# TensorE's work of a slot in fewer groups: two in the first layer's edge loop, one in the third's

### Which function is being tuned?

```python
h = relu(layernorm(x)); x = x + L0(h)   # max over the edges of a destination
h = relu(layernorm(x)); x = x + L1(h)   # two mean-SAGE steps, 64 -> 128 -> 64
h = relu(layernorm(x)); x = x + L2(h)   # mean of an MLP of (node row, edge attributes)
h = relu(layernorm(x)); x = x + L3(h)   # sum of the source rows over each destination
# L0, each edge:   relu([x_dst, x_src - x_dst] @ W1 + b1) @ W2 + b2, then segment_max over dst
# L2, each edge:   relu([x_src, e] @ W1 + b1) @ W2 + b2, then mean over dst, then an MLP on nodes
```

### What does the change do?

In the first layer's loop TensorE's slot becomes two groups. The first is the messages of the slot before and all eight products of the adjacency, with one increment (`l0_built`, now one in a slot). The second is the turned pairs, the turned scan of two slots before and the next expansion, with one increment (`l0_preT`); all its waits stand ahead of it. The other engines wait on these two: the scan on the first, the join, the one-hot rows, the ReLU and the copy of the turned scan on the second. In the third layer's loop the sum of two slots before now stands ahead of the attributes' product, and the two have one increment (`l2_pre`). What is computed stays the same.

```diff
             def evac0(n, b, s, pair):
-                act.wait_ge(S("l0_built"), n * 2 + pair + 1)
+                act.wait_ge(S("l0_built"), n + 1)
...
-            def relu0(m, s):
-                act.wait_ge(S("l0_preT"), m + 1)
+            def relu0(m, s, ahead=1):          # ahead=2 in the first layer's loop
+                act.wait_ge(S("l0_preT"), m + ahead)
                 if not isinstance(m, int) or m >= 2:
-                    act.wait_ge(S("l0_msg"), m - 1)
+                    if ahead > 1:
+                        act.wait_ge(S("l0_built"), m)
+                    else:
+                        act.wait_ge(S("l0_msg"), m - 1)
...
             def join0(n, s, b):
-                dve.wait_ge(S("l0_pre"), n + 1)
-                if not isinstance(n, int) or n >= 2:
-                    dve.wait_ge(S("l0_preT"), n - 1)
+                dve.wait_ge(S("l0_preT"), n + 1)
...
-            def scan0(m, s, b):
-                dve.wait_ge(S("l0_msg"), m + 1)
+            def scan0(m, s, b, general=True):
+                if general:
+                    dve.wait_ge(S("l0_msg"), m + 1)
+                else:                           # the first layer's loop
+                    dve.wait_ge(S("l0_built"), m + 2)
...
             def add_even(m, s):
-                    dve.wait_ge(S("l2_sum"), m + 1)
+                    dve.wait_ge(S("l2_pre"), m + 3)
...
+            def msg_and_build0(n, s):
+                known = isinstance(n, int)
+                if not known or 1 <= n <= EVEN:
+                    pe.wait_ge(S("l0_relu"), n)
+                    if not known or n >= 2:
+                        pe.wait_ge(S("l0_scan"), n - 1)
+                    msg0(n - 1, (s - 1) % SLOTS)
+                pe.wait_ge(S("l0_hot"), n + 1)
+                if not known or n >= 1:
+                    pe.wait_ge(S("l0_evac"), n * 2)
+                for g in range(SLOT_G):
+                    at = (g % 2) * GROUP_COLS
+                    ins = mm(ps[:, 4 + g // 2, at:at + HOT], ADJ["oh_low"][:, s % 2, g, :], ADJ["oh_hot"][:, s % 2, g, :],
+                             start=True, stop=True)
+                ins.then_inc(S("l0_built"), 1)
+
+            def turns_and_expand0(b, s):
+                n = b * DEPTH + s
+                known = isinstance(n, int)
+                if not known or n < EVEN:
+                    pe.wait_ge(S("l0_joined"), n + 1)
+                if not known or n >= 1:
+                    pe.wait_ge(S("l0_relu"), min(n, EVEN) if known else n)
+                if not known or n >= 2:
+                    pe.wait_ge(S("l0_scan"), n - 1)
+                if not known or n >= 3:
+                    pe.wait_ge(S("l0_turned"), n - 2)
+                pe.sem_inc(S("pe_begun"), 1)
+                if not known or n < EVEN:
+                    ins = pairs0(n, s)
+                if not known or n >= 2:
+                    ins = turn0(n - 2, s % 2)
+                if not known or n + 1 < EVEN:
+                    ins = expand0(n + 1, (s + 1) % DEPTH, b + (s + 1) // DEPTH)
+                ins.then_inc(S("l0_preT"), 1)
...
             def slot0(b, s):
-                n = b * DEPTH + s
-                known = isinstance(n, int)
-                if not known or 1 <= n <= EVEN:
-                    msg0(n - 1, (s - 1) % SLOTS)
-                build0(n, s, 0)
-                if not known or n < EVEN:
-                    pairs0(n, s)
-                if not known or n + 1 < EVEN:
-                    expand0(n + 1, (s + 1) % DEPTH, b + (s + 1) // DEPTH)
-                build0(n, s, 1)
-                if not known or n >= 2:
-                    turn0(n - 2, s % 2, min(n + 1, EVEN) if known else n + 1)
+                msg_and_build0(b * DEPTH + s, s)
+                turns_and_expand0(b, s)
...
+                def sum_and_pre(n, s, i):       # the third layer's loop
+                    if not isinstance(n, int) or n >= 2:
+                        ins = sum_even(n - 2, (s - 2) % SLOTS)
+                    if not isinstance(n, int) or n < EVEN:
+                        ins = pre_even(n, s, i)
+                    ins.then_inc(S("l2_pre"), 1)
...
                     for s in range(SLOTS):
-                        pre2(i * SLOTS + s, s, i, 1)
-                        sum_even(i * SLOTS + (s - 2), (s - 2) % SLOTS)
+                        sum_and_pre(i * SLOTS + s, s, i)
```

More of the change, by code:

```diff
@@ L523, in p_windows @@
                 if not isinstance(n, int) or n >= DEPTH:
-                    sp.wait_ge(S("l0_pre"), n - (DEPTH - 1))
+                    sp.wait_ge(S("l0_preT"), n - (DEPTH - 1))
                 for h in range(2):
@@ L927, in evac0, with turned0 @@
                                built[:, :, 0:HOT].rearrange("p g (h j) -> p g h j", j=GROUP)).then_inc(S("l0_evac"), 1)
-            def relu0(m, s):
-                act.wait_ge(S("l0_preT"), m + 1)
+            def relu0(m, s, ahead=1):
+                act.wait_ge(S("l0_preT"), m + ahead)
                 if not isinstance(m, int) or m >= 2:
-                    act.wait_ge(S("l0_msg"), m - 1)
+                    if ahead > 1:
+                        act.wait_ge(S("l0_built"), m)
+                    else:
+                        act.wait_ge(S("l0_msg"), m - 1)
                 nc.scalar.activation(L0E["pre"][:, s % 2, :], ps[:, 1, 0:PAIRS_E], ACT.Relu).then_inc(S("l0_relu"), 1)
-            def turned0(m, s, done):
-                act.wait_ge(S("l0_turn"), m + 1)
+            def turned0(m, s, done, general=True):
+                if general:
+                    act.wait_ge(S("l0_turn"), m + 1)
+                else:
+                    act.wait_ge(S("l0_preT"), m + 4)
                 if not isinstance(m, int) or m >= SLOTS:
@@ L950, in slot0 @@
                 if real:
-                    relu0(n, s % SLOTS)
+                    relu0(n, s % SLOTS, 2)
                 evac0(n, b, s, 1)
                 if not isinstance(n, int) or n >= 2:
-                    turned0(n - 2, (s - 2) % SLOTS, b * 2 + (s - 2) // SLOTS)
+                    turned0(n - 2, (s - 2) % SLOTS, b * 2 + (s - 2) // SLOTS, False)
             def slot_p(b, s):
@@ L1400, in ohT0 @@
                 if not isinstance(n, int) or n >= 2:
-                    dve.wait_ge(S("l0_pre"), n - 1)
+                    dve.wait_ge(S("l0_preT"), n - 1)
                 vec.tensor_scalar(L0E["ohT"][:, s % 2, :].rearrange("p (h e) -> p h e", h=2),
@@ L1417, in join0 @@
                                   rows0[:, s, :, :].rearrange("p (h j) f -> p h j f", h=2), ALU.add).then_inc(S("l0_joined"), 1)
-            def scan0(m, s, b):
-                dve.wait_ge(S("l0_msg"), m + 1)
+            def scan0(m, s, b, general=True):
+                if general:
+                    dve.wait_ge(S("l0_msg"), m + 1)
+                else:
+                    dve.wait_ge(S("l0_built"), m + 2)
                 dve.wait_ge(S(f"l0_mask{s // SLOTS}"), b * 32 + 32)
-                if not isinstance(m, int) or m >= 2:
+                if general and (not isinstance(m, int) or m >= 2):
                     dve.wait_ge(S("l0_turn"), m - 1)
@@ L1438, in low0 @@
                 if not isinstance(n1, int) or n1 >= 2:
-                    dve.wait_ge(S("l0_built"), n1 * 2 - 2)
+                    dve.wait_ge(S("l0_built"), n1 - 1)
                 one_hots0(b, s, ADJ["oh_low"], GRP["low"], GROUP_COLS, PART)
@@ L1455, in slot0 @@
                 if not isinstance(m, int) or 0 <= m < EVEN:
-                    scan0(m, (s - 1) % DEPTH, b + (s - 1) // DEPTH)
+                    scan0(m, (s - 1) % DEPTH, b + (s - 1) // DEPTH, False)
                 if not isinstance(n, int) or n + 1 < ROUNDS * DEPTH:
@@ L2167, in expand0, with msg0 @@
                                  L0E["win"][:, s, k // 2, piece * D:(piece + 1) * D], start=piece == 0, stop=piece == 2)
-                ins.then_inc(S("l0_pre"), 1)
+                return ins
             def pairs0(m, s):
+                for j in range(SLOT // 2):
+                    ins = nc.tensor.transpose(ps[:, 1, j * PART:(j + 1) * PART],
+                                              L0E["joined"][:, s % 2, j * PART:(j + 1) * PART], ident[:, :])
+                return ins
+            def msg0(m, s):
+                return mm(ps[:, 2, 0:PAIRS_E], w_msg[:, :], L0E["pre"][:, s % 2, :], start=True, stop=True)
@@ new lines, in turn0 @@
+            def turn0(m, s):
+                for j in range(SLOT // 2):
+                    ins = nc.tensor.transpose(ps[:, 1, PAIRS_E + j * PART:PAIRS_E + (j + 1) * PART],
+                                              L0E["scan"][:, s % 2, j * PART:(j + 1) * PART], ident[:, :])
+                return ins
+            def msg_and_build0(n, s):
[13 more added lines that the diff above has]
+                ins.then_inc(S("l0_built"), 1)
@@ new lines, in slot0, with msg_p, turn_p @@
+            def slot0(b, s):
+                msg_and_build0(b * DEPTH + s, s)
+                turns_and_expand0(b, s)
+            def msg_p(m, s):
```

(61 more changed lines are left out.)

### What did one profiled run look like?

One profiled execution on the slowest core, in us unless ns is written; L12 is line 12 of the kernel. 1 busy time (PEld: TensorE's weight loads), 2 busy tenths in 40 slices (PEclk: granted clock), 3 DMA queues, 4 the chain that ended last, 5 costly groups with the idle time before them and its releaser, 6 DMA issues.

```text
span 12939.9 us, 217125 instructions
## 1 busy us (share of the span) xinstructions
PE 8498.5 (66%) x63586; PEld 7266.8 (56%) x63586; DVE 6149.8 (48%) x13020; ACT 2633.0 (20%) x6078; POOL 6080.9 (47%) x6411
## 2 busy tenths in 40 slices
PE   3454454444444445439999976677777777777778
PEld 3333333333333333328999975566666666666667
DVE  6555555556555665552012223444444444444445
ACT  2333333333333333320000001111111111111110
POOL 3555555555555555550000035555555555555553
PEclk8666666666666666669999975677767666766667
DMA  3444444444444444448999952333333333333346
GB/s 95 141 140 139 136 135 138 140 139 125 140 139 137 136 136 140 140 139 319 360 347 378 378 201 52 86 107 111 111 109 111 110 109 111 110 110 110 110 112 194
DMA packets 1111610, 1998.90 MB, mean 154 GB/s; under 512 B 424418, under 2 KB 833696, under 8 KB 1062577
## 3 DMA queue, kind: packets, MB, share of 16 engines
q1 hardware_dynamic: 879006, 1667.53, 38.3%
q0 software_dynamic: 205584, 317.44, 10.7%
q10 hardware_dynamic: 26626, 9.63, 0.3%
HBM read 1557.17 MB, written 436.69 MB: 154 GB/s over the span
## 4 chain that ended last, share of the span: by engine, by line
PE 36%; another core or an unknown queue 23%; issue 21%; DVE 13%; DVEq 3%; ACT 1%; DMA 1%; ACTq 0%; POOL 0%; SPq 0%; POOLq 0%
PE ps L2328 12%; PE ps L2492 4%; PE ps L2514 4%; PE ps L2206 4%; PE ps L2436 4%; DVE oh_hot L1432 3%; DVE oh L1311 2%; PE ps L2166 2%; PE ps L2178 2%; PE ps L2186 2%; DVE big L1427 1%; DVE l_part L1921 1%; PE ps L2195 1%; DVE big L1889 1%
## 5 line engine op out<-in xcount | busy, mean ns | idle before, releaser
L758 POOL DMA_INDIRECT rows<-q_table,idx x3125 | 2953.9, 945 | 2562.0 <-ACT idx L910 1596.0
L835 POOL DMA_INDIRECT rows<-r_table,idx x3128 | 2966.0, 948 | 2227.8 <-ACT idx L866 1312.6
L926 ACT CAST xh<-ps 128x784 f32 (+1 forms) x1568 | 1301.1, 830 | 3095.5 <-remote 1963.1
L2492 PE MATMUL ps<-act,oh 128*128 128x128 f32 x6256 | 1409.0, 385 | 733.6 <-issue 345.9
L1728 DVE TENSOR_TENSOR act<-ps,rows 128x512 f32<-128x512 f32 x782 | 539.1, 689 | 2759.8 <-remote 2241.8
L2492 PEld LDWEIGHTS ps<-act,oh 128*128 128x128 f32 x6256 | 1175.5, 276 | 918.7 <-issue 496.5
L2195 PE MATMUL ps<-ident,big 128*128 128x128 f32 x1564 | 471.1, 401 | 1856.4 <-issue 1855.0
L2328 PE MATMUL ps<-big,ring 128*128 128x192 bf16 x18144 | 1581.9, 246 | 12.8 <-DMA ring<-adjacency 12.3
L2328 PEld LDWEIGHTS ps<-big,ring 128*128 128x128 bf16 x18144 | 1549.5, 98 | 22.9 <-DMA ring<-adjacency 13.0
L2436 PE MATMUL ps<-w_e,ea 32*128 32x128 f32 x6256 | 1314.8, 356 | 269.2 <-issue 260.2
L2514 PE MATMUL ps<-big 128*128 (+1 forms) x8764 | 1260.6, 310 | 298.4 <-issue 275.9
(11 more groups left out here) (276 smaller groups left out, 8252.3 us busy)
## 6 DMA issues: line engine op xcount, KB each, us to landing
ring<-adjacency SPq DMA_DIRECT2D x202, 1792.0 KB
big<-adjacency SPq DMA_DIRECT2D x626, 448.0 KB, 7.8
ring<-adjacency SPq DMA_DIRECT2D x188, 1344.0 KB
adjacency<-xh SPq DMA_DIRECT2D x196, 896.0 KB
adjacency<-xh SPq DMA_DIRECT2D x196, 672.0 KB
rel_row<-edge_rel SPq DMA_DIRECT2D x391, 256.0 KB
scan_table<-big SPq DMA_DIRECT2D x391, 256.0 KB
big<-p_table SPq DMA_DIRECT2D x1564, 48.0 KB
```

The lines of the kernel that those rows point to most:

```text
L758: nc.gpsimd.indirect_dma_start(out=rows0[:, s, k, :], out_offset=None, in_=q_table, in_offset=bass.IndirectOffsetOnAxis(idx[:, s, k:k + 1] ...
L835: nc.gpsimd.indirect_dma_start(out=rows[:, s, k, :], out_offset=None, in_=r_table, in_offset=bass.IndirectOffsetOnAxis(idx[:, s, k:k + 1], ...
L926: nc.scalar.copy(adj_out[:, bass.ds(b % 2, 1), :, at:at + HALF_G * GROUP].rearrange("p o h (g j) -> p g (o h) j", j=GROUP), built[:, :, 0: ...
L2492: ins = mm(ps[:, 4 + s % 2, 0:HID], L2E["oh"][:, s, k, :], L2E["act"][:, s, k, :], start=k == 0, stop=k == SLOT - 1)
```

### How fast was the old version?

| what | number |
| --- | --- |
| time, median of 3 runs (lowest, highest) | 10005.22 us (10004.78, 10007.91) |
| span of the profiled execution | 12939.9 us |
| busy in it: PE, PEld, DVE | 8498.5, 7266.8, 6149.8 us |
| busy in it: ACT, POOL | 2633.0, 6080.9 us |
| 400 to 5800 us (first layer's loop): PE busy, granted clock | 2620.49 us, 0.66 |
| 7000 to 12600 us (mostly the third's loop): PE busy, granted clock | 4314.39 us, 0.71 |
| one copy of the adjacency out of PSUM (L926), mean | 830 ns |
| third layer's loop, PE busy: L2436, L2492, L2514 | 1314.8, 1409.0, 1260.6 us |

### What was predicted before the run?

GpSimd's gathers were taken as the bound: 7,689 us for 6,253 gathers plus 2,316 us outside both loops gives 10,005 us. The change's effects summed to zero, so the forecast was 10,005 us, range 9,920 to 10,130 us.

### Faster or slower?

New time over old: 1.0047, so close to no change.

| | before | after |
| --- | --- | --- |
| time, median of 4 runs (lowest, highest) | 10006.56 us (10004.78, 10008.97) | 10053.77 us (10046.57, 10057.07) |
| ratio to before, 95% interval | | 1.0047 (1.0035 to 1.0059) |
| span of the profiled execution | 12939.9 us | 10055.2 us |
| that execution's own time | none on record | 10057.07 us |

The changed kernel is slower by 47 us, 0.47%. The two profiles can't be subtracted: the one of before was taken in an execution 29% longer than its timed runs, the one of after in an execution as long as its timed runs. Of the kernel before there is no profile at its true speed, so the runs further down stand in for it. These are lines of the page of after: the span, the busy times, and the granted clock in 40 slices.

A forecast was written before the change was run, and what follows sets the result against it.

The forecast's parts named there:

- The bound: First and third layers' loops: GpSimd's gathers set the pace, 1.23 us each, 4.92 us a slot.
- The 1.23: Both loops: us per gather, from 10,005 less 2,316 us outside the loops, leaving 7,689 us for 6,253 gathers.
- the long waits of TensorE: Profile of the kernel before: TensorE's long waits would be mostly the profiler's own.
- The first layer's ring: First layer's loop: new serial ring of 5.0 us plus some 0.4 at slow clock, 4.3 at mean clock, below 4.92.
- The step that failed: Third layer's loop: TensorE 5.1 us a slot at 0.7 clock; join behind the sum costs little while a unit fills the gap.
- its own bound of 4.92: Both loops: us a slot that the gathers take, about what gather and gap need back to back.
- The named way to slower: Both loops: a quarter of slots at low clock, ring 0.5 to 0.8 us over gathers, about 250 us, 10,255 in all; slower: 0.28.
- the range: Whole kernel: predicted time between 9,920 and 10,130 us.
- the likeliest case: Whole kernel: time within 0.2% of before, predicted 10,005 us, chance 0.48.

### Why was the prediction wrong?

**The bound was right, its numbers less so.** The prediction said that both loops run at the pace of GpSimd's gathers, about 1.23 us each. It is 1.250 us: 3,125 gathers of the first layer in 3906.4 us. The 1.23 was what was left after 2,316 us for the time outside both loops, and that came from a profile that was 29% too long. In the changed kernel's profile it is 10055.2 - 3906.4 - 3962.6 = 2186 us. The two add up to the time of before whatever the split, so that the sum comes out doesn't bear out the 1.23. The prediction put the long waits of TensorE in that profile down to the profiler. They belonged to that one execution: a kernel with the first layer's six pieces untouched was profiled at a span of 10051.8 us.

**The first layer's ring was harmless, as said.** A ring is a chain of waits that comes back to where it began, and a slot can't be shorter than it. The prediction put the new serial ring (products, pairs, scan, expansion, ReLU, copy) at 5.4 us a slot at the slow clock and 4.3 us at the mean one, and let it pass under 4.92. Scaled to the clock of 0.66 its own rows give about 4.5 and not 4.3. A turn at the slow clock takes about 4.5 us, and with the first layer's part alone the kernel took 10005.86 us, 1.0001 of before.

**The step that failed** is the one on the third layer: that the join behind the sum costs little while a unit fills the gap, with TensorE's work taken at a clock of 0.7 for the whole loop. That step put TensorE at 5.1 us a slot, over its own bound of 4.92, without a word on it; on the changed kernel's page the same three groups (L2523, L2531, L2554) take 1168.5 + 1165.5 + 1034.8 us, 4.3 us a slot. The work did fit. What didn't fit was the ring that the new order makes, which was named and not summed, though the first layer's was. Summed by the changed kernel's rows it is join and add 1.26 to 1.38 us with their hand-overs, sum 2.08, attributes' product 2.04: 5.4 to 5.5 us against 5.0 of gathers. And the loop was averaged over slots with different limits. The last layer's units begin only in the 97th slot. In the 96 slots ahead of it no unit fills the gap, TensorE's clock is 0.50, and there the loop loses: these slots take 529.5 us, against 481.6 with the old third loop, 48 us. The next 104 slots give 7 back, the last 581 lose 4, and the third layer's gathers take 44 us longer in all.

**The main cause** is the new order, not the merged increment. In the third layer's loop the attributes' product for the next join now stands behind a sum that must wait for the add of two sums before, and that add stands on VectorE right behind the last join. So join, add, sum, product and join follow one another in every slot. Put the product ahead of the sum again and keep one increment: 10005.94 us, beside 10005.43 of the kernel before. Keep the new order and give each its increment: 10050.47 us. Keep order and increment and give the sums four PSUM banks in that stretch, so that the wait for the near add goes: 10013.14 us, at the same low clock. The order, the wait for the near add and the low clock make the loss together: with any one of them taken away, all or most of it is gone.

**The clock made the ring too long.** TensorE was granted 0.50, the 1.2 of 1.2 and 2.4 GHz, in the stretch without units. In 485 us of it TensorE stood idle 116 us ahead of the sums, 85 for VectorE's add and 31 for ScalarE's ReLU. The new order didn't bring the low clock: the old third loop has 0.52 there and loses nothing, as its product doesn't wait for the add. Four idle-time products more in each of 80 slots raised the grant to 0.73 and took the time to 10012.96 us. The Trainium skill, TensorE: Matmul & The Clock Gate, section What's actually happening, says that the array's clock is gated by how busy TensorE has lately been, with half rate as the idle default; the trace agrees (0.50, then 0.73 with more work).

**The named way to slower was near in kind and wrong in place.** The prediction gave a quarter of the slots at the low clock in both loops, 250 us. It was 96 of 782 slots, 12%, in one loop, and 47 us. The time lay inside the range; the likeliest case, no change, did not hold, and a loss of 0.47% is clear of the measurement.

What stays open: the 4 us of the last 581 slots, seen in one profile of each, and why the two kernels that cut the ring another way (four banks, more products) end 9 us over before, when their third layer's gathers take only 4 to 5 us more than in the old loop (3922.2 and 3923.0 against 3918.2).

### What carries over to other kernels?

When two pieces of an in-order engine are swapped or merged, write down what each waits for and who waits for it, and sum the ring that the later piece closes; a piece with a late wait put ahead of one that was ready early turns two overlapped paths into one. Sum it for each stretch of the loop that has other work in it, at that stretch's granted clock: the mean over the loop hid the 12% of slots that lost. Merging the increments themselves moved nothing here: with both merges and the old order in the third layer's loop the kernel took 10005.94 us, beside 10005.43 of before.

### What did the runs show of the hardware?

- Work added to TensorE made the kernel faster: with 320 more 128x128 f32 products in the stretch without units it was 9 us over before in place of 47. The granted clock went from 0.50 to 0.73 there, and eight passes of the sum took 1.16 us at full clock in place of 2.07.
- A gather of 128 rows occupies GpSimd for 0.944 us at the median and starts every 1.250 us when nothing holds it, in both loops. The Trainium skill, Perfetto Trace Analysis, section DMA Instruction — SWDGE (GPSIMD), says that the recorded end of such a DMA is when its descriptors are written and not when the data is there; the trace agrees. With the third layer's product ahead of the sum, the 37th join waited for its rows and started at 6137.67 us, 1.64 us behind the recorded end of its slot's fourth gather (6135.09 + 0.94), and GpSimd had begun two more gathers by then.
- One profiled execution of the kernel before was 2,935 us longer than its timed runs; six of other kernels, and that of the changed one, were within 10 us of their own medians. Why that one was drawn out isn't shown.
